# A 16-head attention stage: V products over four column strips, q/k rows at partitions 0 and 64, maxima through one transpose and a DMA

### Which function is being tuned?

```python
# x: (32, 256, 128); H = 16 heads, hd = 8
q, k, v = heads(ln(x) @ Wq + bq), heads(ln(x) @ Wk + bk), heads(ln(x) @ Wv + bv)
q, k = _apply_3d_rope(q, ...), _apply_3d_rope(k, ...)
attn = softmax(einsum('bhqd,bhkd->bhqk', q, k) * hd ** -0.5)
ctx = einsum('bhqk,bhkd->bhqd', attn, v)
x = x + (merge(ctx) @ Wo + bo)
x = x + ffn(ln(x)); x = x + attention_b(ln(x)); x = x + ffn(ln(x))
```

### What was edited?

The V products of four pairs go out together, one column strip after the other, in two groups of 32 instructions instead of four of 16, and the exponentials of a whole sequence are kept. The q and k rows of a pair's two heads lie at partitions 0 to 47 and 64 to 111, so that k needs no zeros and no copy for each head, and a product reads 48 (or 51) rows of one half. The maxima of four pairs and both heads are turned by one transpose for each half of the tokens, copied to a tile of 24 rows, and two DMAs bring them to the rows behind the q rows. ORDER_A is new: all sixteen `max` have lag 1 and all eight `st` lag 2, and the stage has 35 steps instead of 36.

```diff
 ORDER_A = [
...
+    ("max", 1, 0), ("xnT", 0, 0), ("read_xnT", 0, 0), ("st", 2, 0), ("max", 1, 1), ("cut_max", 2, 1), ("pv", 3, 1),
+    ("read_pv", 3, 0), ("max", 1, 2), ("st", 2, 1), ("main", 0, 0), ("read_main", 0, 0), ("mT", 2, 1), ("read_mT", 2, 1),
+    ("max", 1, 3), ("rot", 0, 0), ("read_rot", 0, 0), ("cut", 0, 0), ("max", 1, 4), ("st", 2, 2), ("cut", 0, 1),
+    ("ctx", 3, 0), ("read_ctx", 3, 0), ("max", 1, 5), ("st", 2, 3), ("max", 1, 6), ("v", 0, 0), ("read_v", 0, 0),
+    ("ctxT", 3, 0), ("read_ctxT", 3, 0), ("max", 1, 7), ("xb", 3, 0), ("st", 2, 4), ("max", 1, 8), ("proj", 3, 0),
+    ("ln", -1, 0), ("max", 1, 9), ("read_proj", 3, 0), ("st", 2, 5), ("max", 1, 10), ("max", 1, 11), ("pv", 2, 0),
+    ("rstd2", 3, 0), ("rstd", -1, 0), ("cut_max", 1, 0), ("st", 2, 6), ("max", 1, 12), ("scale2", 3, 0), ("max", 1, 13),
+    ("mT", 1, 0), ("read_mT", 1, 0), ("xnT2", 3, 0), ("read_xnT2", 3, 0), ("scale", -1, 0), ("st", 2, 7), ("max", 1, 14),
+    ("conv", 3, 0), ("read_conv", 3, 0), ("keep", 3, 0), ("max", 1, 15), ("bn", 3, 0),
 ]
...
         q_stack = sb("q_stack", [P, RING, NPAIR, SEQ], BF16)
-        k_stack = sb("k_stack", [P, RING, NH, SEQ], BF16)
+        k_stack = sb("k_stack", [P, RING, NPAIR, SEQ], BF16)
         v_aug = sb("v_aug", [P, RING, QT, NPAIR, 2, VW + HW])
-        nmax = sb("nmax", [P, 2, QT, 4, 2])
-        nmax_rest = sb("nmax_rest", [P, 2, QT, 4, 2])
-        nmax_parts = sb("nmax_parts", [P, 2, QT, 4, 2, 3], BF16)
-        probs = sb("probs", [P, 4, 2, QT, SEQ])
+        nmax = sb("nmax", [P, 2, QT, 2, 4])
+        nmax_rest = sb("nmax_rest", [P, 2, QT, 2, 4])
+        nmax_parts = sb("nmax_parts", [P, 2, QT, 2, PARTS, 4], BF16)
+        max_rows = sb("max_rows", [2 * PARTS * 4, 2, SEQ], BF16)
+        probs = sb("probs", [P, NPAIR, 2, QT, SEQ])
         ctxT_raw = sb("ctxT_raw", [P, 2, SEQ])
...
                         if what == "st":
                             if k % 4 == 0:
-                                pe.wait_ge(act_read, act_turn(s if k == 0 else s - 1, "mT", k // 4) + 1)
-                            if k == 0:
-                                pe.wait_ge(stack_in, 16 * 4 * (b + 1))
-                            for par in range(2):
-                                h = 2 * k + par
-                                need(pe, probs_ok, NH * b + h - 2)
-                                for kt in range(QT):
+                                pe.wait_ge(max_in[k // 4], 16 * 2 * (b + 1))
+                            need(pe, probs_ok, NH * b + 2 * k - 1)
+                            for kt in range(QT):
+                                for par in range(2):
+                                    rows = slice(par * HALF, par * HALF + FULLROWS)
                                     mm = nc.tensor.matmul(
-                                        st_bank[:, (h + v) % RING, kt, :],
-                                        k_stack[0:DATA + MAXROWS, v, h, kt * P:(kt + 1) * P],
-                                        q_stack[0:DATA + MAXROWS, v, k, :], start=True, stop=True)
-                                mm.then_inc(st_ps, 1)
+                                        st_bank[:, (2 * k + par + v) % RING, kt, :],
+                                        k_stack[rows, v, k, kt * P:(kt + 1) * P],
+                                        q_stack[rows, v, k, :], start=True, stop=True)
+                                    if kt == QT - 1:
+                                        mm.then_inc(st_ps, 1)
                         elif what == "pv":
-                            pe.wait_ge(probs_ok, NH * b + 4 * k + 4)
+                            pe.wait_ge(probs_ok, NH * b + 8 * k + 8)
                             if k == 0:
                                 need(pe, pv_ok, b)
-                                pe.wait_ge(dve_read, dve_turn(s - 1, "v") + 1)
-                                pe.wait_ge(v_fill, 2)
-                            for pair in (2 * k, 2 * k + 1):
-                                j = pair % 4
-                                for par in range(2):
-                                    for kt in range(QT):
+                                pe.wait_ge(dve_read, dve_turn(s - 2, "v") + 1)
+                            for par in range(2):
+                                for kt in range(QT):
+                                    for j in range(4):
+                                        pair = 4 * k + j
                                         mm = nc.tensor.matmul(
-                                            pv_bank[VW * j:VW * (j + 1), pair // 4, :],
+                                            pv_bank[VW * j:VW * (j + 1), k, :],
                                             v_aug[:, v, kt, pair].rearrange("p a b -> p (a b)")[:, VW * par:VW * (par + 1)],
-                                            probs[:, pair % 4, par, kt, :],
+                                            probs[:, pair, par, kt, :],
                                             start=(par == 0 and kt == 0), stop=(par == 1 and kt == QT - 1))
                             mm.then_inc(pv_ps, 1)
                         elif what == "max":
                             if k == 0:
                                 pe.wait_ge(stack_in, 16 * 4 * (b + 1))
                             need(pe, max_ok, 16 * b + k - 1)
+                            rows = slice(k % 2 * HALF, k % 2 * HALF + ROWS)
                             for qt in range(QT):
                                 mm = nc.tensor.matmul(s_bank[:, k % 2, qt, :],
-                                                      q_stack[0:DATA, v, k // 2, qt * P:(qt + 1) * P],
-                                                      k_stack[0:DATA, v, k, :], start=True, stop=True)
+                                                      q_stack[rows, v, k // 2, qt * P:(qt + 1) * P],
+                                                      k_stack[rows, v, k // 2, :], start=True, stop=True)
                             mm.then_inc(s_ps, 1)
                         elif what == "mT":
                             pe.wait_ge(nmax_ok, 2 * b + k + 1)
-                            pe.wait_ge(v_fill, 2)
-                            for j in range(4):
-                                for qt in range(QT):
-                                    mm = nc.tensor.transpose(
-                                        act_bank_bf[DATA:DATA + MAXROWS, j * SEQ + qt * P:j * SEQ + (qt + 1) * P],
-                                        nmax_parts[:, k, qt, j].rearrange("p a b -> p (a b)"), m.ident_bf[:])
+                            for qt in range(QT):
+                                mm = nc.tensor.transpose(
+                                    act_bank_bf[0:2 * PARTS * 4, qt * P:(qt + 1) * P],
+                                    nmax_parts[:, k, qt].rearrange("p r c t -> p (r c t)"), m.ident_bf[:])
                             mm.then_inc(act_ps, 1)
...
                         if what == "st":
-                            need(act, pv_ps, 4 * b + k // 2 - 1)
+                            need(act, pv_ps, 2 * b + k // 4 - 1)
                             for par in range(2):
                                 h = 2 * k + par
                                 act.wait_ge(st_ps, NH * b + h + 1)
-                                nc.scalar.activation(probs[:, k % 4, par].rearrange("p b c -> p (b c)"),
+                                nc.scalar.activation(probs[:, k, par].rearrange("p b c -> p (b c)"),
                                                      st_bank[:, (h + v) % RING].rearrange("p b c -> p (b c)"), ACT.Exp,
                                                      scale=HD ** -0.5).then_inc(probs_ok, 1)
                         elif what == "read_pv":
-                            act.wait_ge(pv_ps, 4 * (b + 1))
+                            act.wait_ge(pv_ps, 2 * (b + 1))
                             nc.scalar.copy(ctxT_raw[:], pv_bank[:]).then_inc(pv_ok, 1)
                         elif what == "read_mT":
-                            nc.scalar.copy(q_stack[DATA:DATA + MAXROWS, v, 4 * k:4 * k + 4, :].rearrange("p a b -> p (a b)"),
-                                           act_bank_bf[DATA:DATA + MAXROWS, :]).then_inc(act_read, 1)
+                            need(act, max_in[k], 16 * 2 * b)
+                            nc.scalar.copy(max_rows[:, k, :], act_bank_bf[0:2 * PARTS * 4, 0:SEQ]).then_inc(act_read, 1)
...
-                            nc.vector.tensor_reduce(nmax[:, k // 8, :, k // 2 % 4, k % 2], s_bank[:, k % 2], AX.X,
+                            nc.vector.tensor_reduce(nmax[:, k // 8, :, k % 2, k // 2 % 4], s_bank[:, k % 2], AX.X,
                                                     ALU.max, negate=True).then_inc(max_ok, 1)
...
-                            whole = nmax[:, k].rearrange("p a t r -> p (a t r)")
-                            left = nmax_rest[:, k].rearrange("p a t r -> p (a t r)")
-                            part = nmax_parts[:, k].rearrange("p a t r c -> p (a t r) c")
```

(71 more changed lines are left out.)

7 lines of the change are left out of this document (3 added, 4 removed).

### What does the profiler show before the change?

The page is one execution under the profiler, slowest core; times in us unless marked ns, Lnnn a source line. Parts: engine busy times, 40 slices in busy tenths (PEclk is TensorE's granted clock), DMA queues, the critical chain, the costliest instruction groups (busy, mean ns, idle before and its releaser), DMA issues. The chain is left out here.

```text
span 1740.8 us, 34514 instructions
## 1 busy us (share of the span) xinstructions
PE 1325.6 (76%) x7488; PEld 862.3 (50%) x7488; DVE 1233.7 (71%) x5063; ACT 893.3 (51%) x2285; POOL 777.6 (45%) x1455
## 2 busy tenths in 40 slices
PE   2899999999999999999956766666776663555554
PEld 1455555555555555555524544544555542444442
DVE  4656666666666666665517888888888945999998
ACT  0245455455454454454445666666666645555554
POOL 4444344344344344343104666666666651444444
PEclk9999999999999999999976888888888875555555
DMA  5332232232232231232101111111111101111111
GB/s 156 94 79 58 71 84 55 72 84 55 72 84 53 74 84 51 75 84 57 36 27 35 38 38 39 37 38 36 41 34 41 34 19 40 54 54 56 55 53 34
DMA packets 140975, 99.38 MB, mean 57 GB/s; under 512 B 14719, under 2 KB 135488, under 8 KB 140864
## 3 DMA queue, kind: packets, MB, share of 16 engines
q1 hardware_dynamic: 140882, 98.45, 20.4%
HBM read 48.06 MB, written 46.14 MB: 54 GB/s over the span
## 5 line engine op out<-in xcount | busy, mean ns | idle before, releaser
L500 DVE TENSOR_REDUCE nmax<-s_bank 128x2 f32<-128x512 f32 x512 | 335.1, 687 | 287.4 <-PE s_bank L387 287.0
L458 ACT ACTIVATE probs<-st_bank 128x512 f32<-128x512 f32 x512 | 278.3, 598 | 268.7 <-PE st_bank L361 263.7
L376 PE MATMUL pv_bank<-probs,v_aug 128*32 128x256 f32 x2048 | 359.8, 382 | 0.0
L376 PEld LDWEIGHTS pv_bank<-probs,v_aug 128*32 128x32 f32 x2048 | 170.1, 109 | 154.0 <-issue 25.6
L990 DVE MATCH_REPLACE8 f_left<-f_top,f_left 128x128 f32<-128x128 f32 x768 | 204.0, 282 | 0.0
L387 PE MATMUL s_bank<-k_stack,q_stack 96*128 96x256 bf16 x1024 | 182.1, 279 | 10.5 <-DMA k_stack<-stack_hbm 4.6
L986 DVE MAX8 f_top<-f_left 128x8 f32<-128x128 f32 x768 | 166.7, 282 | 0.3
L814 PE MATMUL f_logit_bank<-w_gate,f_xa 65*128 65x256 f32 x256 | 122.3, 630 | 57.6 <-DMA f_xn_f<-xn_hbm 57.6
L361 PE MATMUL st_bank<-q_stack,k_stack 102*128 102x256 bf16 x1024 | 159.9, 273 | 2.5 <-ACT probs L458 1.2
L586 POOL TENSOR_TENSOR qkT<-rope_terms 128x256 f32<-128x256 f32 x64 | 46.4, 725 | 241.9 <-DVE rope_terms L247 241.9
L1046 POOL TENSOR_TENSOR f_gates<-f_e_all,f_e_left 128x512 f32<-128x512 f32 x64 | 81.3, 1270 | 159.1 <-ACT f_e_left L912 156.1
(11 more groups left out here) (118 smaller groups left out, 2671.2 us busy)
## 6 DMA issues: line engine op xcount, KB each, us to landing
stack_hbm<-parts SPq DMA_DIRECT2D x128, 96.0 KB, 2.2
q_stack<-stack_hbm SPq DMA_DIRECT2D x64, 192.0 KB, 3.0
k_stack<-stack_hbm SPq DMA_DIRECT2D x64, 192.0 KB, 3.4
stack_hbm<-parts SPq DMA_DIRECT2D x128, 64.0 KB, 2.1
xn_hbm<-xn SPq DMA_DIRECT2D x64, 128.0 KB, 2.1
xnT_hbm<-xnT SPq DMA_DIRECT2D x64, 128.0 KB, 2.3
f_xnT_f<-xnT_hbm SPq DMA_DIRECT2D x64, 128.0 KB, 2.1
f_xn_f<-xn_hbm SPq DMA_DIRECT2D x64, 128.0 KB, 2.1
```

Of the source, the lines that this page charges most:

```text
L376: mm = nc.tensor.matmul(pv_bank[VW * j:VW * (j + 1), pair // 4, :], v_aug[:, v, kt, pair].rearrange("p a b -> p (a b)")[:, VW * par:VW * ( ...
L458: nc.scalar.activation(probs[:, k % 4, par].rearrange("p b c -> p (b c)"), st_bank[:, (h + v) % RING].rearrange("p b c -> p (b c)"), ACT.E ...
L500: nc.vector.tensor_reduce(nmax[:, k // 8, :, k // 2 % 4, k % 2], s_bank[:, k % 2], AX.X, ALU.max, negate=True).then_inc(max_ok, 1)
```

### What were the times without the change?

| what | value |
|---|---|
| timed runs, median | 1745.55 us |
| span of the profiled execution | 1740.8 us |
| stretch 110 to 510 us (attention): TensorE, VectorE, ScalarE, GpSimd busy | 380.38, 247.20, 191.06, 156.41 us of 400 |
| the same stretch: granted TensorE clock | 1.00 |
| stretch 880 to 1400 us (feed-forward and second attention): TensorE, VectorE busy | 345.56, 414.48 us of 520 |
| the same stretch: granted TensorE clock | 0.83 |
| VectorE, row maxima (L500) | 512 instructions, 335.1 us busy, 687 ns each |
| TensorE, V products (L376) | 2048 instructions, 382 ns mean of one |

### What was expected?

A closed chain in attention was to bound the kernel: 8.8 + 3.4 + 12.85 = 25.1 us a turn. Saving 33 us, plus 8 us of drain, gave 1705 us; 7 us for the clock made 1712 us, range 1670 to 1785.

### What happened to the run time?

Change in run time: +2.0%.

The kernel became slower: 1779.18 us median (1778.33 to 1780.99, 4 runs) against 1745.03 us (1743.5 to 1747.78, 4 runs), a ratio of 1.0199 with a 95% interval of 1.0185 to 1.0214.

The account below looks back on a forecast made before the run.

Parts of the forecast that it names:

- The forecast sum: Attention stage, one turn per sequence: 8.8 + 3.4 + 12.85 = 25.1 us, 1.0 us less than before.
- a lower clock may stretch the first part: Attention stage: TensorE idles in each turn, and its clock of 0.83 may add some 0.2 us, 7 us in all.
- the first part: Attention turn, first maximum to read of second projection: V products, two projections, transposes, maxima and score products, 8.8 us.
- the stacks need 12.85 us: Attention turn, after the first cut: twelve writes 7.4 us, k loads starting 1.4 and 0.65 us later, landing after 3.4 us.
- 1.0 us a turn gives 33 us: Attention stage: a turn of 25.1 us instead of 26.12 us, over 32 sequences, was to save 33 us.
- the closed chain: Attention stage: first maximum waits for stacks cut in the step before, closing one turn per sequence, 25.1 us.
- The shorter drain: End of the attention stage: the shorter drain was to save some 8 us.
- The rival for the other side: Attention stage: little strip overlap, lower clock, first part 2.5 us longer; turn 27.6 us, 1785 us; chance of slower 0.24.
- 0.07 forecast: Attention stage, V products round four column strips: 0.07 us for each of 64 instructions, 4.5 us a sequence instead of 11.2.

### Why was the prediction wrong?

The prediction said 1712 us, likely faster; 1779.18 us was measured.

*The main cause.* The V products round the four strips are worth 167 us: with them alone, in the old order, the kernel took 1576.8 us, 20.9 us a turn at a granted clock of 1.00. The rest of the change takes that back and 34 us more. With all of the change but its order the kernel took 1848.0 us: TensorE waited for the DMA of the maxima for 79.9 of 300 us, a wait that the changed kernel does not show in that stretch. In the new order the work of one sequence hangs in a chain that closes once in each turn: TensorE waits for the stacks at the head of the step and only then projects the next sequence, whose stacks are written and loaded for the next wait. TensorE idles ahead of that wait, its clock falls to 1.2 GHz there, and the low level lasts into the head of the step. A turn is 27.3 us, 6.4 us more. With useless products added that keep TensorE going, the turns of the same order whose clock stayed at 1.00 took 24.7 and 24.9 us, the added products included. So the order, the rows and the DMA of the maxima together cost some 3.8 us a turn against 20.9, and the lower clock, with what goes along with it, some 2.5 us. With the projections and cuts ahead of the stack wait, and added products there too, a turn at a clock of 1.00 took 21.9 us. So most of the 3.8 us is the chain of the order, and about 1 us is left for the rest.

The forecast sum had a turn of 25.1 us, 0.2 us more for the clock, and 1.0 us gained in each of 32 sequences. Three of its terms failed; they follow in the order of their size.

*That a lower clock may stretch the first part by 0.2 us, 7 us in all.* This failed most. The first part, from the first maximum to the end of the second projection's read, takes 9.7 us in the changed kernel (9.8 in the turn shown, 400.36 to 410.16) and 7.9 us in turns at full clock, in the run with the added products. The clock's part is some 1.9 us a turn, an estimated 55 to 60 us over the stage. The forecast took the clock as a mean over the stage, read from another stage. But the low level falls upon one stretch of each turn, and that stretch runs into the critical part: the V products there took 2.89 us instead of 1.93. With the projections and cuts moved ahead of the stack wait the kernel took 1726.1 us, the head of its step still at 1.2 GHz, and with 34 added products in each turn on top 1625.6 us.

*That the stacks need 12.85 us from the first write to the next first maximum.* It is 14.2 to 14.3 us (413.52 to 427.81 in the turn shown). The twelve writes take 7.9 us instead of 7.4, and the k loads land after 4.0 us instead of 3.4. At a clock of 1.00 throughout it was 13.5 us; why the loads land earlier in those turns is not shown.

*That 1.0 us a turn gives 33 us over 32 sequences.* The 26.12 us of a turn are those of the filled pipeline. With the fill, the 31 turns of the kernel before take 25.3 us on the mean, so turns of 25.1 us throughout would have gained some 6 us. In the new order the chain closes from the first turn: the first three took 78.1 us instead of 51.8.

*What held, and by luck.* The mechanism of the closed chain was right, and from the first sum of the cut to the first write it is 3.4 us, as forecast. The turn of 25.1 us came true at full clock (24.7 us), but partly by luck: the work of the first part was put at 8.8 us and took 7.9, the stacks at 12.85 and took 13.5. The shorter drain was to give 8 us and gave 21.4, and the earlier start gave 7.5, which hid part of the miss. The rival for the other side (strips that overlap little and a lower clock, a turn of 27.6 us, 1785 us) came close in its number. Of its causes only the clock came: the strips overlap (0.060 us each, 0.07 forecast), and its first part of 11.3 us took 9.7.

*A second chain.* The chain of the stacks is not the only one. With four of the twelve writes left out, 2.2 us of it, the 31 turns became 1.1 us shorter on the mean and 0.6 us in the later ones, while the clock of many turns fell to 0.75. TensorE then no longer waited for the stacks. A chain of nearly the same length goes over GpSimd (cuts, bias, VectorE's residual, last maxima, their cut) to TensorE's turn of the maxima, a few products ahead of the head of the step; with the bias moved ahead of the cuts as well, 18 us more went and the stack wait was back. How much of either step is the clock's was not taken apart.

*What stays open:* whether the products of 48 and 51 rows in two halves cost or save anything by themselves, and whether they have a part in the clock's fall. No run had the rows without the DMA of the maxima. The order with added products is still 49 us behind the V products alone. At full clock its turn is about 1 us longer, some 30 us over the stage; what makes that 1 us was not taken apart.

The Trainium skill says in "TensorE: Matmul & The Clock Gate", section "Part 3: Packing small matmuls — row/col tiling", that products whose outputs lie in different column groups run at the same time; this case's trace agrees, with 0.060 us for each instruction round four strips against 0.176 us strip by strip. The same page of the Trainium skill describes in "HAM oscillation — how this bites in real kernels" a loop whose clock falls anew in every round because TensorE waits for a transfer in each. The trace agrees that it falls anew, with a granted clock of 0.50 for about 10 us of a 27.3 us turn; here it fell ahead of the wait for the transfer, in a wait of 1.70 us for GpSimd.

### What carries over to other kernels?

When the engine that sets the pace is relieved, look for the loop over the sequence that closes next, and for every chain of about that length: shortening one by 2.2 us gave 1.1 us a turn on the mean here. Ask also from which turn on it closes: a gain of the filled pipeline does not hold for the turns that fill it. Take the lower clock not as a mean but as a stretch with a place in the turn, and ask whether the critical work stands there; a few useless products in the idle stretch ahead of it were worth 31 us in one order and 100 us in another. A copy that becomes a DMA brings its landing time and its place in an in-order queue with it: the V products round the strips (1576.8 us alone) were better taken without the rest of the change.

### What did the runs show of the hardware that was not expected?

The clock fell without any wait of TensorE over 1.7 us: the trace names waits of 1.23, 0.21 and 1.70 us, with products of 0.39 us between them, and the granted clock falls within the third, at about 421.5 us. With added products the time scattered: nine of ten runs lay between 1736.63 and 1756.04 us, and neighbouring turns of one execution took 24.74 and 29.21 us, while 13 runs of the kernel before on that chip lay between 1741.08 and 1747.05 us.

The four loads of 192 KB landed later with the new rows: 4.0 us against 3.4 us from issue for k, 3.3 against 3.0 for q, though each k load now writes whole rows and the kernel's DMA packets fell from 140975 to 121516. It does not hang on the distance of the writes ahead of them. In the old order the twelve writes took 9.13 us, with a gap, and the k loads still landed after 4.0 us, while with the old rows and the strips alone it was 3.5 us behind 9.18 us of writes. The new rows and the DMA of the maxima were not taken apart in this either. SyncE's queue now needs 0.36 us for each k load instead of 0.60, so the two follow more closely; whether that is the reason was not tested.
